# Moving the second level's row transposes from the convolution into the ranking

**Profiler page.** The page is one execution under the profiler, slowest core; times in us unless marked ns, Lnnn a source line. Parts: engine busy times, 40 slices in busy tenths (PEclk is TensorE's granted clock), DMA queues, the critical chain, the costliest instruction groups (busy, mean ns, idle before and its releaser), DMA issues.

```text
span 802.7 us, 10401 instructions
## 1 busy us (share of the span) xinstructions
PE 725.9 (90%) x3808; PEld 397.8 (50%) x3808; DVE 279.4 (35%) x722; ACT 227.0 (28%) x426; POOL 147.4 (18%) x133
## 2 busy tenths in 40 slices
PE   3899999989979699999999989789876798998898
PEld 2556554465535555554445456444444343444355
DVE  5777675044375533110011011511233435115601
ACT  4566632122056432111011023520323211112311
POOL 5699800000024250210010000240030000000000
PEclk9999979999989999999999989999898999999799
DMA  8355279997003940410220003269328001100001
GB/s 295 134 189 205 103 313 405 369 324 265 1 1 119 403 135 1 158 60 33 64 78 26 27 27 158 79 226 396 125 72 314 1 1 29 77 1 7 1 1 53
DMA packets 33400, 105.84 MB, mean 132 GB/s; under 512 B 6104, under 2 KB 15216, under 8 KB 30032
## 3 DMA queue, kind: packets, MB, share of 16 engines
q1 hardware_dynamic: 27984, 82.35, 28.1%
q0 software_dynamic: 5376, 22.94, 8.3%
HBM read 75.12 MB, written 46.93 MB: 152 GB/s over the span
## 4 chain that ended last, share of the span: by engine, by line
PE 79%; DVE 9%; ACT 6%; DMA 3%; issue 2%; POOL 1%; DVEq 0%; ACTq 0%; POOLq 0%
PE ps L1401 21%; PE ps L1654 21%; PE ps L1358 6%; PE ps L1556 5%; PE ps L1314 4%; PE ps L1726 4%; PE ps L1354 3%; PE ps L1746 2%; PE ps L1509 2%; PE ps L1321 2%; PE ps L1387 2%; PE ps L1639 1%; ACT mid L817 1%; DMA big<-adj_unit,perm 1%; ACT mid L698 1%
## 5 line engine op out<-in xcount | busy, mean ns | idle before, releaser
L1401 PE MATMUL ps<-big,mid 128*128 128x512 f16 (+1 forms) x768 | 178.0, 391 | 7.4 <-DVE mid L967 2.6
L1654 PE MATMUL ps<-big 128*128 (+1 forms) x768 | 167.4, 379 | 2.4 <-DVE big L1224 2.0
L1401 PEld LDWEIGHTS ps<-big,mid 128*128 128x128 f16 (+1 forms) x768 | 76.3, 100 | 101.6 <-issue 22.0
L1654 PEld LDWEIGHTS ps<-big 128*128 (+1 forms) x768 | 74.7, 98 | 91.2 <-issue 2.9
L682 ACT ACTIVATE mid<-ps 128x512 f32<-128x512 f32 (+2 forms) x53 | 30.0, 590 | 245.3 <-PE ps L1654 137.7
L1321 PE MATMUL ps<-ident,ones 128*128 128x512 f16 x224 | 57.5, 400 | 0.4 <-DVE big L1126 0.4
L1556 PE MATMUL ps<-mid,big 128*128 128x512 f32 (+1 forms) x84 | 44.7, 638 | 10.1 <-ACT big L784 8.8
L1358 PE MATMUL ps<-mid 128*128 128x512 f32 x96 | 51.6, 620 | 0.0
L987 DVE SCALAR_TENSOR_TENSOR big<-ps,big 128x512 f16<-128x512 f32 x64 | 41.8, 686 | 25.3 <-ACT big L718 25.3
L577 POOL TENSOR_TENSOR mid<-mid 128x2048 f32<-128x2048 f32 x11 | 49.8, 4525 | 0.0
L1224 DVE COPY big<-ps 128x1024 f16<-128x1024 f16 x16 | 10.4, 687 | 103.6 <-PE ps L1639 103.3
(11 more groups left out here) (209 smaller groups left out, 806.5 us busy)
## 6 DMA issues: line engine op xcount, KB each, us to landing
adjT_part<-big SPq DMA_DIRECT2D x8, 2048.0 KB, 22.1
big<-adjT_part SPq DMA_DIRECT2D x8, 2048.0 KB, 13.2
mid<-in_adj SPq DMA_DIRECT2D x12, 1024.0 KB, 4.8
res<-in_adj SPq DMA_DIRECT2D x4, 1024.0 KB, 4.8
a1T_rows<-mid SPq DMA_DIRECT2D x8, 512.0 KB, 2.6
a_rows<-big SPq DMA_DIRECT2D x8, 512.0 KB, 2.6
x_nat<-in_x SPq DMA_DIRECT2D x4, 256.0 KB, 4.0
features<-mid SPq DMA_DIRECT2D x1, 1024.0 KB, 26.6
```

The lines of the kernel that those rows point to most:

```text
L1401: ins = T.matmul(ps[:, q, :], xx[:, k, :], atp[j][:, k, q * 512:(q + 1) * 512], start=start and n == 0, stop=stop and n == len(pairs) - 1, ...
L1654: ins = T.matmul(ps[:, bk.bank(f"sel0_{c}_{half}"), :], sel_b[c % 3][jb][:, k, :], sel_l[jl][:, k, half * 512:(half + 1) * 512], start=sta ...
```

**Starting point.**

| what | value |
| --- | --- |
| time, median of 3 runs | 804.83 us (804.58 to 804.94) |
| the profiled execution: its own time, its span | 804.47 us, 802.7 us |
| TensorE busy | 725.9 us, 90% of the span |
| ScalarE, VectorE, GpSimd busy | 227.0, 279.4, 147.4 us |
| share of TensorE in the chain that ended last | 79% |
| 481 to 501 us (convolution of level 1): TensorE, ScalarE busy | 20.00, 7.76 us, granted clock 1.00 |
| 507 to 513.5 us (most of the ranking): TensorE, ScalarE busy | 4.52, 3.69 us, granted clock 0.74 |

**Computes.**

```python
A = adj
for i in range(1, DEPTH + 1):
    A2 = _augment(A)                       # (A+I) @ (A+I), without its diagonal
    x, A, perm = _topk_pool(x, A2, pool_w[i - 1])   # score, top half, A[perm][:, perm]
    x = _bn(jax.nn.relu(_gcn(x, A, conv_w[i], conv_b[i])), bn_g[i], bn_b[i])
    ...
```

**Patch.** The convolution of level 1 carries no set of transposes any more. Each of the eight tiles of the ranking is followed by two sets, those of one row tile. A tile of the ranking with sets has no filler matmuls (`idle_product`) ahead of its counts, as before; this now holds for all eight. The order of the sets and the two staging buffers are the same.

```diff
         def between(g, n):
-            return {1: {0: [("dnrow", 0)], 2: [("dnrow", 1)],
-                        **{3 + i: [("nat", i // 2, i % 2)] for i in range(12)}},
+            return {1: {0: [("dnrow", 0)], 2: [("dnrow", 1)]},
                     2: {0: [("dnrow", 0), ("nat", 0, 0)], **{rt: [("nat", rt, 0)] for rt in range(1, 4)}},
...
         def nat_in_pooling(l, t):
-            return [(6 + t // 2, t % 2)] if l == 1 and t < 4 else []
+            return [(t, 0), (t, 1)] if l == 1 else []
```

**Estimate beforehand.** TensorE was taken to bound the time: the stretch to the gather grows 10.0 us, the convolution gives back 5.3 us, net 4.7 us slower. Forecast 809.6 us, range 806.6 to 812.4 us.

**Effect.** Change in run time: +0.92%.

The kernel became slower: 811.32 us (median of 4 runs, 809.25 to 812.86) against 804.71 us (median of 4, 800.84 to 804.94). The ratio is 1.0092 with a 95% interval of 1.0052 to 1.0132, so 7.4 us, between 4.2 and 10.6 us (the two medians themselves lie 6.6 us apart). The profiled execution after has a time of 812.38 us and a span of 810.5 us.

What follows compares the result with a forecast made beforehand.

Steps and rivals of the forecast that it cites:

- The saving in the convolution: In level 1's convolution, 12 sets of four transposes leave TensorE's chain at 0.44 us each: 5.3 us saved.
- The limits in the ranking: Ranking, per row tile: TensorE at slow pace 1.92 us, ScalarE's copies 1.2 us, two staging buffers 1.9 us; 1.92 us taken.
- TensorE's pace: In the ranking, two sets of transposes at TensorE's slow speed, 0.96 us each, make 1.92 us a row tile.
- ScalarE's term: In the ranking, ScalarE needs two copies of 0.60 us, 1.2 us a row tile.
- buffer term: In the ranking, a buffer is free after two copies and a landing, 3.8 us; two buffers pass a row tile in 1.9 us.
- the 10.0 us forecast: Growth of the stretch from the ranking's first count to the gather, from 8.9 us to 18.9 us.
- The last landing: Before the gather, the last write's landing adds 2.6 us; it had hidden behind the making of the permutation.
- The way to the other side: Ranking: TensorE fast, landings short, only 12 copies (7.2 us) count, about 2.8 us fitting ScalarE's idle time: about 804.0 us; faster by over 0.2%: 0.05.

**Why the prediction was right in direction and low in size.**

The main cause of the measured slowdown is the landing of the row writes: a row tile's copy cannot start before an earlier write has landed in device memory and set its staging buffer free, and the first gather needs the last write. By moving all 16 sets (of four transposes each) into the ranking the change put those landings, which the convolution's matmuls had hidden, into a short stretch that ends in the gather. The clearest sign is a kernel with all 16 sets and copies in the ranking whose copies wait for no write, and whose writes are issued early from other tiles: it took 801.06 us, not above the 803.01 us of the kernel before in runs made together with it (ratio 0.9966, 0.9935 to 0.9997). With one staging buffer instead of two the time rose to 827.99 us (ratio 1.0318) and the stretch from the first count of the ranking to the first gather from 21.65 to 34.90 us. With six buffers the stretch fell to 16.52 us and the time to 806.4 us, 4.7 us above before instead of 7.4 us, a difference that the times alone do not clear of noise.

The profiles give this account of the stretch, which was 8.86 us before and grew by 12.8 us: 5.0 us for the twelve more sets and copies (all sets in the ranking with no write tied to them: 13.87 us), 2.7 us for the last landing left open (six buffers: 16.52 us), and 5.1 us for the waits on two buffers (21.65 us). The convolution gives back 4.9 us, so 7.9 us net. The split is rough and depends on the order. TensorE's clock was low for three row tiles with two buffers and without tied writes, and full with six buffers. And with two buffers the permutation itself was ready only 0.28 us before the last landing, as the waits on buffers had held up TensorE; the last landing stands open by about 4 us only once those waits are gone.

The two stretches do not account for all of each time. Behind the first gather the three kernels whose row writes all fall into the ranking took 285.6 (six buffers), 287.7 (two) and 288.2 us (one), with a granted clock of 0.89 to 0.94 in the first 30 us of it. The kernel before, the one with only the convolution's part of the change and the one without tied writes took 284.6, 284.2 and 282.3 us, with 1.00. These are single profiles, and the cause stays open.

- The saving in the convolution. It was forecast as 12 sets of 0.44 us, 5.3 us, all on the chain. The convolution became 4.9 us shorter, and with that part alone (the sets of six row tiles left out, four sets in the ranking as before) the kernel was 4.4 us faster (2.7 to 6.2 us). Right.
- The limits in the ranking. Three were put close together: TensorE's slow pace with 1.92 us a row tile, ScalarE's copies with 1.2 us, two buffers with 1.9 us. The sum then named TensorE's pace, and this step failed. TensorE was slow for the first three row tiles only (eight transposes 1.95, 1.95 and 1.83 us), then took 1.07 us, and soon waited for banks. What set the pace was the two buffers. That the forecast came near is in part luck: the limit that it named and the one that acted had been put at nearly the same pace. ScalarE's term was too small, as it left out ScalarE's share of the comparisons: with six buffers ScalarE was busy for 10.50 of 10.50 us, 1.3 us a row tile.
- The size of the buffer term. A landing of 2.6 us and two copies were to make a turn of 3.8 us for two row tiles. The three turns on the chain, from the second write to the eighth, took 3.78, 4.13 and 5.44 us, 13.35 us where the sum had six row tiles of 1.92 us, 11.5 us, as the landings on the chain were 2.60, 2.94, 4.26 and 2.68 us. Another 0.8 us passed from the last landing to the gather, which the sum had left out. That is nearly all of the 2.8 us by which the stretch grew more than the 10.0 us forecast.
- The last landing. It was forecast to stand open after the change where it had hidden behind the permutation. It did end last, at 522.07 us with the gather right behind it, but the permutation had become nearly as late. With six buffers the gather still waited for the last write, about 4 us beyond the permutation.
- The way to the other side. It asked for TensorE at full speed and landings short enough not to count, 804.0 us. With full speed (granted clock 1.00 over the whole ranking of the six-buffer kernel) the time was still 4.7 us above before: ScalarE's copies no longer waited, but the last landing stood open. With the landings taken off the chain it was 801.06 us, 2.7 us below before.
- The time. 809.6 us was forecast, 811.32 us measured, inside the range of 806.6 to 812.4 us. The prediction's direction and the landing at the end held; its pace of TensorE did not.

In the Trainium skill, the page DMA: Bandwidth & Descriptors, section Anatomy of one DMA, says of a transfer on the GpSimd path that its fixed cost is mostly the wait until its last byte is confirmed in the target memory, and gives for that path a fit of 2.0 us plus bytes over 436 GB/s. For one row tile (524,288 bytes) that makes an estimate of 3.2 us. The writes here go by SyncE's queue, and with one buffer most landed in 2.60 to 2.65 us; the measured time is the one to use. No run here splits a landing into its parts.

The page Trainium Kernel Development and Optimization of the Trainium skill, section Best Practices, advises double buffering to overlap DMA with compute. The runs here agree for one buffer against two (828.0 against 811.3 us), and show that two were too few once the copies came in a burst: with six the stretch to the first gather was 5.1 us shorter.

**What to carry to other kernels.**

A transpose that costs engine time among matmuls may pay there for something else: it spreads the writes behind it over a stretch long enough to hide their landings. Before such work is moved into a shorter stretch, add up the copies and the landing of one write and divide by the number of buffers: no write can follow another faster than that on average. Then ask whether the last write has anything left to hide behind. More buffers cure the first (5.1 us of the stretch here) but not the second.

**What the runs showed of the hardware.**

- The landing of one and the same 512 KB write is not steady. With a single staging buffer, so that no other write of rows was in flight, most took 2.60 to 2.65 us, one 2.78 and one 4.91 us.
- Overlapped writes land later each but move more. With six buffers the median was 3.9 us and the last 5.21 us; eight writes, 4.19 MB, took from the first issue at 504.23 to the last landing at 517.88 us, about 307 GB/s over the whole. One write at a time in 2.61 us is about 201 GB/s.
- TensorE's granted clock differed over the same instructions. In the six-buffer kernel it was 1.00 in the ranking; without the tied writes it was 0.50 at first, that is 1.2 GHz instead of 2.4 GHz, though TensorE was busy for 5.96 of 6.00 us (stretch, length, busy us of each engine, granted clock, DMA share, GB/s; first the six-buffer kernel):

```profile
502.10:512.60 10.50, 10.02 (x107) 8.84 (x108) 5.41 (x25) 10.50 (x22) 1.65 (x2) 1.00 0.66 263
```

and the kernel without tied writes:

```profile
503.00:509.00 6.00, 5.96 (x47) 5.81 (x48) 2.96 (x9) 4.84 (x9) 1.65 (x2) 0.50 0.00 0
```

Ahead of both stood the same scores. What decided the clock in one execution or the other stays open; a profile is one execution.
